# Cross-attention's row of maxima, written by the reduction without a sign change

## The chip, the cores and the metric

The kernel runs on the eight cores of one Trainium2 chip. Cores 0 to 3 compute the first of two batch elements and cores 4 to 7 the second; the four cores of an element compute everything up to the expert layer in the same way and then a quarter of the output's columns each. No core waits for another. The metric is the device time of the slowest core in microseconds, as the median over runs.

## The reference

A Perceiver block on `x` (2 x 512 x 512) with a context of 8192 rows per batch element, in fp32:

```
x = x + cross_attention(layernorm(x), ctx, mask)   # 16 heads of 32, 8192 keys
x = x + self_attention(layernorm(x))               # 16 heads of 64
x = x + expert_ffn(layernorm(x))                   # 8 experts, each takes its 128 best tokens
```

Cross-attention is the part that is changed. Per head it is `softmax(q k^T / sqrt(32)) v` over keys that the mask allows:

```
qm = split(q @ Wq.T + bq); km = split(k @ Wk.T + bk); vm = split(v @ Wv.T + bv)
scores = einsum('bnlh,bnph->bnlp', qm, km) / sqrt(32)
attn = softmax(where(mask, scores, -1e8), axis=-1)
out = einsum('bnlp,bnph->bnlh', attn, vm)
```

## The kernel before

Each core works through stages: normalising rows and projecting queries and keys (up to 244 us), forming the values beside the first maxima (up to 438 us), the heads of cross-attention (up to about 1310 us), then output projection, self-attention, routing and experts. Every engine has an instruction list in program order, written out by hand, and the engines meet at semaphores.

In `cross_attention` the scores are made with the keys on the partitions: one matmul (L558) takes a tile of 128 keys and all 512 queries. It contracts over 98 rows: three times 32 rows of queries and keys split into high and low parts, one row that carries the mask (constant 1 on the queries' side), and one row that subtracts the query's maximum. In this last row the keys' side is a constant 1, stored once to DRAM by `cross_queries` as `scr["ones"]` and loaded into row 97 of the key ring, and the queries' side is minus the maximum. ScalarE then takes the exponential of each score tile (L664) into a ring of eight pairs of tiles.

The maxima are found a head ahead. For each head there are 16 steps (`leading`, L515, on TensorE: four matmuls of 512 keys each; `look`, L697, on VectorE: adds the mask's bias and takes the maximum over 2048 products, into one element of `mx`). `MAXIMA_AT` says at which of the 64 tiles of a head each step stands in the program order. Behind a head's last `look`, VectorE reduces `mx` to `top` (L702) and multiplies by -1 into column 1 of `row` (L704); column 0 of `row` is a constant 1. TensorE's `turn` (L529, eight matmuls of 128 columns at tile 53 of the head before) brings `row` into two rows of a PSUM bank, and ScalarE copies them into the queries' tile (L634).

TensorE's order in a head is: score tiles (L558) through three PSUM banks; three tiles behind them the value matmuls (L574) in groups of three tiles, each with one matmul for the denominators (L576); the maxima steps; at tile 10 the outputs of the head before (`outputs`, L541 and L543, short matmuls of 33 and 1 columns); at tile 53 the next head's `turn`. GpSimd adds pairs of exponentials for the denominators (L685), 20 times a head, and once over the halves (L689). VectorE also divides the outputs (L709 the reciprocal, L711 the product) behind `outputs`. SP issues all transfers, each key quarter once the ring's slot has been scored.

Of the kernel before, what the change touches and what calls it, by code (L numbers as in the profile page):

```python
# [20 lines left out]
P = 128  # L21
# [23 lines left out]
def semaphores_again(nc, ctx, prefix, names):  # L45

    s = {n: nc.alloc_semaphore(f"{prefix}_{n}") for n in names.split()}

    def zero():
        nc.all_engine_barrier()  # L50
        nc.clear_and_free_semaphores(list(s.values()))
        nc.all_engine_barrier()

    ctx.callback(zero)
    return s
# [6 lines left out]
def words(ap):  # L62

    return ap.bitcast(F32)
# [87 lines left out]
def cross_queries(nc, g, xT, ins, scr, w, c, early):  # L152


    with ExitStack() as ctx:  # L155
        s = semaphores(nc, ctx, "q", "early mask ones whi wlo chi bias bias16 prod full hi lo stored")
        m = buffers(nc, ctx, "q", full=([P, NB * KT, BANK], F32),
                    hi=([P, NB * KT, BANK], F32R), lo=([P, NB * KT, BANK], F32R),
                    mask=([P, NB * CTX // P], U8), bias=([P, NB * CTX // P], F32R),
                    bias16=([P, NB * CTX // P], BF16), ones=([P, CTX // P], F32R))  # L160
        block = ctx.enter_context(nc.Block())

        @block.sync
        def _(sp):
            sp.dma_start(m["mask"][:], ins["mask"].rearrange("b (p c) -> (b p) c", c=NB * CTX // P)).then_inc(s["mask"], 16)
            waits = fetch(sp, s["early"], early)
            sp.wait_ge(s["ones"], 1)
            sp.dma_start(scr["ones"].rearrange("o (p c) -> (o p) c", p=P), words(m["ones"][:])).then_inc(s["stored"], 16)
            sp.wait_ge(s["bias"], 1)
            sp.dma_start(scr["maskbias"].rearrange("b (p c) -> (b p) c", c=NB * CTX // P), words(m["bias"][:])).then_inc(s["stored"], 16)  # L170
            sp.wait_ge(s["bias16"], 1)
            sp.dma_start(scr["bias16"].rearrange("b (p c) -> (b p) c", c=NB * CTX // P), m["bias16"][:]).then_inc(s["stored"], 16)
            for n in range(NB * KT):
                sp.wait_ge(s["lo"], n + 1)
                for i, part in enumerate((m["hi"], m["lo"])):
                    sp.dma_start(scr["q"][i, n * P:(n + 1) * P], words(part[:, n])).then_inc(s["stored"], 16)
            sp.wait_ge(s["early"], waits)
            sp.wait_ge(s["stored"], 16 * (3 + 2 * NB * KT))

        @block.tensor  # L180
        def _(pe):
            for n in range(NB * KT):
                b, f = n // KT, n % KT
                for k in range(KT):
                    last = nc.tensor.matmul(g["ps"][:, n, :], w["wq"][:, k, f * P:(f + 1) * P],
                                            xT[:, k, b * S:(b + 1) * S], start=(k == 0), stop=(k == KT - 1))
                last.then_inc(s["prod"], 1)

        @block.vector
        def _(dve):  # L190
            nc.vector.memset(words(m["ones"][:]), 1.0).then_inc(s["ones"], 1)
            dve.wait_ge(s["mask"], 16)
            nc.vector.tensor_scalar(m["bias"][:], m["mask"][:], 1.0, MASKED, ALU.subtract, ALU.mult).then_inc(s["bias"], 1)
            nc.vector.tensor_scalar(m["bias16"][:], m["mask"][:], 1.0, MASKED, ALU.subtract, ALU.mult).then_inc(s["bias16"], 1)
            for i, (lo, raw, hi) in enumerate(((w["wk_lo"], w["wk"], w["wk_hi"]), (w["wv_lo"], w["wv"], w["wv_hi"]))):
                dve.wait_ge(s["whi"], i + 1)
                nc.vector.tensor_tensor(lo[:], raw[:], hi[:].bitcast(F32), ALU.subtract).then_inc(s["wlo"], 1)
            for j in range(2):
                dve.wait_ge(s["chi"], j + 1)
                nc.vector.tensor_tensor(c["lo"][:, j], c["raw"][:, j], c["hi"][:, j].bitcast(F32), ALU.subtract)  # L200
            for n in range(NB * KT):
                dve.wait_ge(s["prod"], n + 1)
                nc.vector.tensor_scalar(m["full"][:, n, :], g["ps"][:, n, :], w["bq"][:, n % KT:n % KT + 1], None,
                                        ALU.add).then_inc(s["full"], 1)
                dve.wait_ge(s["hi"], n + 1)
                nc.vector.tensor_tensor(m["lo"][:, n, :], m["full"][:, n, :], m["hi"][:, n, :].bitcast(F32),
                                        ALU.subtract).then_inc(s["lo"], 1)

        @block.scalar
        def _(act):  # L210
            for hi, raw in ((w["wk_hi"], w["wk"]), (w["wv_hi"], w["wv"])):
                nc.scalar.copy(hi[:], raw[:]).then_inc(s["whi"], 1)
            act.wait_ge(s["early"], 16 * len(early))
            for j in range(2):
                nc.scalar.copy(c["hi"][:, j], c["raw"][:, j]).then_inc(s["chi"], 1)
            for n in range(NB * KT):
                act.wait_ge(s["full"], n + 1)
                nc.scalar.copy(m["hi"][:, n, :], m["full"][:, n, :]).then_inc(s["hi"], 1)
# [111 lines left out]
def cross_attention(nc, g, ins, scr, raw, wv_hi, wv_lo, early):  # L330
# [65 lines left out]
    k_view = scr["k"].rearrange("s (q t) (h r) c -> s q h r t c", q=QUARTERS, h=XH)  # L396
    v_view = scr["v"].rearrange("t h p c -> h p t c")
    with ExitStack() as ctx:
        s = semaphores_again(nc, ctx, "xa", "early ones rows0 rows bias scored p sum_pool sum_dve pv found looked topped maxed turned row folded given out_read inv "
                             "in0 in1 hi lo vprod vout vs0 vs1 q0 q1 qm0 qm1 km0 km1 v00 v01 v10 v11 k0 k1 k2 k3 k4")  # L400
        raw_in, v_stored = (s["in0"], s["in1"]), (s["vs0"], s["vs1"])
        q_in, qm_in, km_in, v_in = (s["q0"], s["q1"]), (s["qm0"], s["qm1"]), (s["km0"], s["km1"]), [[s[f"v{par}{half}"] for half in range(2)] for par in range(2)]
# [8 lines left out]
        def slot_free(index):  # L411
# [4 lines left out]
        m = buffers(nc, ctx, "xa", k=([P, KRING, QLEN], F32R), km=([P, 2, WIDE, BANK], F32R), bias=([P, WIDE, 4, BANK], BF16),  # L416
                    v=([P, 2, TILES, XD], F32), q=([P, 2, S], F32R), qm=([P, 2, S], F32R),
                    p=([P, RING, 2 * BANK], F32), sums=([P, 2, 2 * BANK], F32), ones=([P, XD], F32),
                    mx=([P, QB, WIDE], F32), top=([P, QB], F32), row=([P, QB, 2], F32), o=([P, S], F32), den=([P, 2, QB], F32))


        hi, lo = (m["k"][:, 1:KRING].rearrange("p s c -> p (s c)")[:, i * CTX // 2:(i + 1) * CTX // 2].rearrange("p (b k c) -> p b k c", b=2, k=KT)
# [11 lines left out]
        def _(sp):  # L434
# [26 lines left out]
            for j in range(VT):  # L461
                if j + 2 < VT:
                    sp.wait_ge(s["lo"], j + 1)
                    sp.dma_start(raw[:, j % 2], ins["ctx"][j + 2]).then_inc(raw_in[j % 2], 16)
                if j == 2:
                    load_q(0)
                    load_q(1)
                    load_leading(1)
                    sp.dma_start(words(m["k"][3 * XD + 1:ROWS_K, 0]), scr["ones"][:, 0:QLEN]).then_inc(s["rows0"], 16)
                    load_k(0)  # L470
                sp.wait_ge(s["vout"], (j + 1) * NC4)
                sp.dma_start(scr["v"][j].rearrange("h p c -> p h c"),
                             formed[:, j % 2].rearrange("p h c e -> p h (c e)")).then_inc(v_stored[j % 2], 16)
                if j == VT - 3:
                    for stored in v_stored:
                        sp.wait_ge(stored, 16 * VT // 4)
                    load_v(0, 0)
            sp.dma_start(words(m["k"][3 * XD + 1:ROWS_K, 1:KRING]), scr["ones"].rearrange("o (s c) -> o s c", s=KRING - 1)).then_inc(s["rows"], 16)
            load_k(1)
            load_k(2)  # L480
            for stored in v_stored:
# [210 lines left out]
        def _(dve):  # L692
            def look(n, idx):
                c, qb = idx // QB, idx % QB
                dve.wait_ge(s["found"], n * QUADS + idx + 1)
                products = g["ps"][:, R:R + 4, :].rearrange("p r x -> p (r x)")
                nc.vector.tensor_tensor_reduce(out=products, in0=products, in1=m["bias"][:, c].rearrange("p r x -> p (r x)"),  # L697
                                               scale=1.0, scalar=-3.0e38, op0=ALU.add, op1=ALU.max,
                                               accum_out=m["mx"][:, qb, c:c + 1]).then_inc(s["looked"], 1)
                if idx == QUADS - 1:  # L700
                    dve.wait_ge(s["looked"], (n + 1) * QUADS)
                    nc.vector.tensor_reduce(m["top"][:], m["mx"][:], AX_X, ALU.max).then_inc(s["topped"], 1)  # L702
                    dve.wait_ge(s["topped"], n + 1)
                    nc.vector.tensor_scalar(m["row"][:, :, 1], m["top"][:], -1.0, None, ALU.mult).then_inc(s["maxed"], 1)  # L704

            def give(n):
                dve.wait_ge(s["folded"], n + 1)
# [835 lines left out]
def perceiver_kernel(nc, ins, out):  # L1543
# [3 lines left out]
        "v": nc.dram_tensor("scr_v", [NB * CTX // BANK, XH, P, (BANK // P) * XD], F32).ap(),  # L1547
        "maskbias": nc.dram_tensor("scr_maskbias", [NB, CTX], F32).ap(),
        "bias16": nc.dram_tensor("scr_bias16", [NB, CTX], BF16).ap(),
        "ones": nc.dram_tensor("scr_ones", [1, CTX], F32).ap(),  # L1550
        "sq": nc.dram_tensor("scr_sq", [2, NB, SH * SD, S], F32).ap(),
        "sk": nc.dram_tensor("scr_sk", [2, NB, SH * SD, S], F32).ap(),
    }
# [131 lines left out]
```

## Time and profile before

| | |
|---|---|
| median of 3 runs | 1915.84 us (1915.81 to 1916.71) |
| the profiled execution's own time | 1917.89 us |
| its span, slowest core (core 4) | 1916.1 us |
| spans of the eight cores | 1900.7 to 1916.1 us |
| mean granted TensorE clock, by core | 0.949 to 0.957 |
| busy in core 4's span | TensorE 90%, VectorE 63%, ScalarE 51%, GpSimd 44% |
| core 4, 488 to 1253 us (from turn 1 to turn 15) | TensorE 728.1 us busy, GpSimd 683.8, VectorE 554.9, ScalarE 491.0 |

Times are read from one profiled execution of the slowest core; a time in a row counts from the start of that core's span. A wait is the idle time of an engine ahead of an instruction, put down to what released it last. The granted clock is given as a share of full speed, 1.00 for 2.4 GHz and 0.50 for 1.2 GHz.

### The profile page before, as it was taken

Reading aid. Unit: us, or ns where it says so; the run is one execution under the profiler, and the core shown is the slowest. Engines: PE = TensorE matmul, PEld = TensorE weight load, DVE = VectorE, ACT = ScalarE, POOL = GpSimd, SP = SyncE. Lnnn points to the kernel's source line nnn. Section 1 sums busy time; section 2 is a strip of 40 time slices with the busy share of each in tenths; the row PEclk is TensorE's granted clock in tenths of the full one; section 3 lists DMA queues with packets and bytes.
Section 4 is the critical chain, followed back from the end, with each engine's and each line's share of the span. In section 5 each row is a group of like instructions: output and inputs, shape, how many; then the busy total and the mean of one; then the engine's idle time right before and its main releaser. Section 6 shows DMA issues by size and latency. Waiting matters only on the chain. (4 is left out here: it accounts for less than half of the span.)

```text
span 1916.1 us, 24652 instructions; the slowest of 8 cores (1900.7 to 1916.1 us)
## 1 busy us (share of the span) xinstructions
PE 1727.1 (90%) x9270; PEld 1019.9 (53%) x9270; DVE 1211.6 (63%) x1302; ACT 979.2 (51%) x1565; POOL 835.6 (44%) x398
## 2 busy tenths in 40 slices
PE   4999789999999999999999999997979984499998
PEld 2788567773333333333333333334856663378887
DVE  4576534445777777777777777725438755677776
ACT  2343233335666666666666666673315531166675
POOL 0000000005888898888899988871015511000000
PEclk8999989998999999999999999997989986699999
DMA  5799997558554344545444445311733405069995
GB/s 173 230 274 292 286 206 214 178 171 186 115 111 104 90 92 110 121 105 120 105 105 93 92 107 121 77 50 44 246 99 101 132 1 187 16 198 333 333 329 197
DMA packets 171098, 294.15 MB, mean 154 GB/s; under 512 B 14114, under 2 KB 92578, under 8 KB 157602
## 3 DMA queue, kind: packets, MB, share of 16 engines
q1 hardware_dynamic: 170980, 292.58, 54.8%
q8 instruction: 74, 1.21, 0.3%
q14 instruction: 44, 0.36, 0.1%
HBM read 231.37 MB, written 61.16 MB: 153 GB/s over the span
## 5 line engine op out<-in xcount | busy, mean ns | idle before, releaser
L697 DVE CUSTOM_DVE_ANT_0 ps<-ps,xa_bias 128x2048 f32<-128x2048 f32 x256 | 588.7, 2299 | 279.5 <-PE ps L515 279.5
L685 POOL TENSOR_TENSOR xa_sums<-xa_p,xa_sums 128x1024 f32<-128x1024 f32 x294 | 698.4, 2375 | 79.3 <-ACT xa_p L664 43.5
L664 ACT ACTIVATE xa_p<-ps 128x512 f32<-128x512 f32 x1024 | 543.5, 598 | 266.0 <-PE ps L558 264.3
L574 PE MATMUL ps<-xa_p,xa_v 128*32 128x512 f32 x2048 | 378.3, 614 | 0.0
L576 PE MATMUL ps<-xa_p,xa_ones 128*32 128x512 f32 x704 | 373.9, 614 | 0.0
L558 PE MATMUL ps<-xa_q,xa_k 98*128 98x512 f32 x1024 | 348.1, 439 | 1.0 <-ACT xa_q L634 0.7
L558 PEld LDWEIGHTS ps<-xa_q,xa_k 98*128 98x128 f32 x1024 | 168.3, 190 | 267.5 <-ACT xa_p L664 221.1
L685 POOL TENSOR_TENSOR xa_sums<-xa_p 128x1024 f32<-128x1024 f32 x16 | 38.1, 2381 | 467.7 <-ACT xa_p L664 467.7
L515 PE MATMUL ps<-xa_km,xa_qm 32*128 32x512 f32 x1024 | 130.8, 500 | 23.5 <-DVE xa_mx L697 23.5
L595 PE MATMUL ps<-w_wv_hi,xa_k 128*128 128x512 f32 x512 | 131.6, 400 | 20.3 <-DVE xa_k L716 20.3
L1491 DVE TENSOR_TENSOR ex_w_lo<-m_parts,ex_w_hi 128x2048 fp32r<-128x2048 f32 x64 | 146.0, 2283 | 2.2 <-ACT ex_w_hi L1464 2.2
L515 PEld LDWEIGHTS ps<-xa_km,xa_qm 32*128 32x128 f32 x1024 | 49.2, 182 | 151.5 <-DVE xa_mx L697 129.8
L1464 ACT CAST ex_w_hi<-m_parts 128x2048 fp32r<-128x2048 f32 x64 | 122.8, 1921 | 6.5 <-DMA m_parts<-in_w_down 5.3
L595 PEld LDWEIGHTS ps<-w_wv_hi,xa_k 128*128 128x128 f32 x512 | 95.7, 190 | 45.4 <-DVE xa_k L716 21.1
L574 PEld LDWEIGHTS ps<-xa_p,xa_v 128*32 128x32 f32 x2048 | 53.2, 108 | 112.3 <-issue 82.3
L292 ACT CAST proj_khi<-proj_kfull 128x512 fp32r<-128x512 f32 x64 | 39.6, 623 | 119.5 <-DVE proj_kfull L315 119.5
L650 ACT COPY xa_p<-ps 128x512 f32<-128x512 f32 x64 | 37.1, 588 | 116.2 <-PE ps L595 116.2
L1413 PE MATMUL ps<-ex_w_hi,m_xin_hi 128*128 128x512 f32 x256 | 76.0, 419 | 9.2 <-DVE ex_w_lo L1491 9.2
L716 DVE TENSOR_TENSOR xa_k<-c_raw,xa_k 128x2048 fp32r<-128x2048 f32 x16 | 36.6, 2289 | 71.3 <-ACT xa_k L640 71.3
L271 PE MATMUL ps<-c_hi,w_wk_hi 128*128 128x512 f32 x256 | 69.5, 394 | 12.2 <-PEq L155 12.2
L1022 POOL TENSOR_TENSOR sa_lo<-sa_full,sa_hi 128x1024 fp32r<-128x1024 f32 x16 | 50.7, 3168 | 64.1 <-ACT sa_hi L1157 64.1
L315 DVE SCALAR_TENSOR_TENSOR proj_kfull<-ps,w_bk,c_mask 128x512 f32<-128x512 f32 x64 | 46.6, 748 | 46.7 <-PE ps L271 26.2
(202 smaller groups left out, 2335.8 us busy)
## 6 DMA issues: line engine op xcount, KB each, us to landing
m_parts<-in_w_gate_up SPq DMA_DIRECT2D x64, 1024.0 KB, 7.7
xa_k<-scr_k SPq DMA_DIRECT2D x192, 256.0 KB
c_raw<-in_ctx SPq DMA_DIRECT2D x32, 1024.0 KB, 11.8
xa_km<-scr_k SPq DMA_DIRECT2D x64, 256.0 KB, 5.9
scr_v<-xa_p SPq DMA_DIRECT2D x16, 1024.0 KB, 5.7
xa_v<-scr_v SPq DMA_DIRECT2D x32, 512.0 KB, 8.8
scr_k<-proj_khi SPq DMA_DIRECT2D x15, 1024.0 KB, 10.1
scr_k<-proj_klo SPq DMA_DIRECT2D x15, 1024.0 KB, 14.0
```

The source lines that it names most:

```text
L271: last = nc.tensor.matmul(g["ps"][:, f, :], weights[:, k, f * P:(f + 1) * P], tile[:, j % 2, k, :], start=(n == 0), stop=(n == 3 * KT - 1))
L515: last = nc.tensor.matmul(g["ps"][:, R + r, :], m["qm"][rows, n % 2, qb * P:(qb + 1) * P], m["km"][rows, n % 2, c, :], start=True, stop=True)
L558: nc.tensor.matmul(slot_bank("score", n, tile), keys, m["q"][0:ROWS_K, n % 2, :], start=True, stop=True).then_inc(s["scored"], 1)
L574: nc.tensor.matmul(g["ps"][j * XD:(j + 1) * XD, O, :], m["v"][:, n % 2, tile, :], weights(n, tile), start=(group == 0), stop=(tile + 3 >= ...
L576: nc.tensor.matmul(g["ps"][3 * XD:4 * XD, O, :], m["ones"][:], weights(n, denominator_tile(group)), start=(group == 0), stop=(group == GRO ...
L595: last = nc.tensor.matmul(g["ps"][:, t, :], tile[:, j % 2, k, t * P:(t + 1) * P], weights[:, k, :], start=(n == 0), stop=(n == 3 * KT - 1))
L664: nc.scalar.activation(m["p"][:, pair % RING, tile % 2 * BANK:(tile % 2 + 1) * BANK], g["ps"][:, SCORES + slot_of["score", n, tile] % SBAN ...
L685: nc.gpsimd.tensor_tensor(mine, m["p"][:, pair % RING, :], mine if i > 1 else m["p"][:, (n * PAIRS + on_pool[n][0]) % RING, :], ALU.add).t ...
L697: nc.vector.tensor_tensor_reduce(out=products, in0=products, in1=m["bias"][:, c].rearrange("p r x -> p (r x)"), scale=1.0, scalar=-3.0e38, ...
L1413: last = nc.tensor.matmul(g["ps"][:, GU + n % 2, :], x[:, k, e, :], w[:, k * 2 * PART:(k + 1) * 2 * PART], start=(count == 0), stop=(count ...
L1464: nc.scalar.copy(m["w_hi"][:, n % HIGHS], slot(n)[:, 0:GATE_UP]).then_inc(s["hi"], 1)
L1491: nc.vector.tensor_tensor(m["w_lo"][:, n % 2], slot(n)[:, 0:GATE_UP], m["w_hi"][:, n % HIGHS].bitcast(F32), ALU.subtract).then_inc(s["lo"], 1)
```

## The change

The constant row of the keys becomes -1, and the queries' row holds the maximum itself. VectorE's reduction writes straight into column 1 of `row`, the multiplication by -1 is gone with the buffer `top` and the semaphore `topped`, and `mx` has two halves, used in turn by even and odd heads.

```diff
-            sp.dma_start(scr["ones"].rearrange("o (p c) -> (o p) c", p=P), words(m["ones"][:])).then_inc(s["stored"], 16)
+            sp.dma_start(scr["minus"].rearrange("o (p c) -> (o p) c", p=P), words(m["ones"][:])).then_inc(s["stored"], 16)
...
-            nc.vector.memset(words(m["ones"][:]), 1.0).then_inc(s["ones"], 1)
+            nc.vector.memset(words(m["ones"][:]), -1.0).then_inc(s["ones"], 1)
...
-                    mx=([P, QB, WIDE], F32), top=([P, QB], F32), row=([P, QB, 2], F32), o=([P, S], F32), den=([P, 2, QB], F32))
+                    mx=([P, 2, QB, WIDE], F32), row=([P, QB, 2], F32), o=([P, S], F32), den=([P, 2, QB], F32))
...
-                    sp.dma_start(words(m["k"][3 * XD + 1:ROWS_K, 0]), scr["ones"][:, 0:QLEN]).then_inc(s["rows0"], 16)
+                    sp.dma_start(words(m["k"][3 * XD + 1:ROWS_K, 0]), scr["minus"][:, 0:QLEN]).then_inc(s["rows0"], 16)
...
-                                               accum_out=m["mx"][:, qb, c:c + 1]).then_inc(s["looked"], 1)
+                                               accum_out=m["mx"][:, n % 2, qb, c:c + 1]).then_inc(s["looked"], 1)
                 if idx == QUADS - 1:
                     dve.wait_ge(s["looked"], (n + 1) * QUADS)
-                    nc.vector.tensor_reduce(m["top"][:], m["mx"][:], AX_X, ALU.max).then_inc(s["topped"], 1)
-                    dve.wait_ge(s["topped"], n + 1)
-                    nc.vector.tensor_scalar(m["row"][:, :, 1], m["top"][:], -1.0, None, ALU.mult).then_inc(s["maxed"], 1)
+                    nc.vector.tensor_reduce(m["row"][:, :, 1], m["mx"][:, n % 2], AX_X, ALU.max).then_inc(s["maxed"], 1)
```

## Rows read from the trace of the kernel before

**Rows 1.** The page: busy time, share and instructions of each engine.

```profile
PE 1727.1 (90%) x9270; PEld 1019.9 (53%) x9270; DVE 1211.6 (63%) x1302; ACT 979.2 (51%) x1565; POOL 835.6 (44%) x398
```

**Rows 2.** Windows, one head: length, engines' busy time, clock, DMA share, GB/s.

```profile
492.00:546.00 54.00, 51.39 (x325) 19.34 (x324) 39.45 (x37) 35.06 (x66) 48.66 (x22) 1.00 0.49 107
```

**Rows 3.** Waits: who waited for whom, us in total, times, longest.

```profile
PEld ps L529 <- DVE xa_row L704: 30.1, 15, 2.3
...
PE ps L529 <- DVE xa_row L704: 16.4, 15, 1.4
```

**Rows 4.** Timeline at one turn: start, duration, engine, line, count, idle before.

```profile
704.57 0.60 PE L574 MATMUL ps<-xa_p,xa_v 128*32 128x512 f32 x3
...
704.73 0.17 DVE L702 TENSOR_REDUCE xa_top<-xa_mx 128x4 f32<-128x16 f32 x1
704.93 1.24 DVE L704 TENSOR_SCALAR xa_row<-xa_top 128x4 f32<-128x4 f32 x1
...
706.23 1.04 PE L529 MATMUL ps<-all_ident,xa_row 128*2 128x128 f32 x8 [1.05 <-DVE xa_row L704]
707.19 0.51 PE L558 MATMUL ps<-xa_q,xa_k 98*128 98x512 f32 x1
```

**Rows 5.** Lists of lines 702 and 704: durations in ns, minimum, median, maximum.

```profile
L702 DVE TENSOR_REDUCE xa_top<-xa_mx x16: 169/170/171, 405.5 to 1250.9; 128x4 f32<-128x16 f32 x16
...
L704 DVE TENSOR_SCALAR xa_row<-xa_top x16: 171/1254/1602, 405.7 to 1251.1; 128x4 f32<-128x4 f32 x16
```

**Rows 6.** Timeline: first sign change (VectorE), and the first turn (TensorE).

```profile
405.74 0.17 DVE L704 TENSOR_SCALAR xa_row<-xa_top 128x4 f32<-128x4 f32 x1
...
438.70 1.04 PE L529 MATMUL ps<-all_ident,xa_row 128*2 128x128 f32 x8 [0.68 <-ACT xa_p L650]
```

**Rows 7.** Timelines of GpSimd: adds in progress at the turn, and the head's.

```profile
698.75 7.40 POOL L685 TENSOR_TENSOR xa_sums<-xa_p,xa_sums 128x1024 f32<-128x1024 f32 x3
...
678.58 40.16 POOL L685 TENSOR_TENSOR xa_sums<-xa_p,xa_sums 128x1024 f32<-128x1024 f32 x16 [0.26 <-ACT xa_p L664]
...
721.74 2.39 POOL L685 TENSOR_TENSOR xa_sums<-xa_p 128x1024 f32<-128x1024 f32 x1 [1.64 <-ACT xa_p L664]
```

**Rows 8.** Timeline of TensorE: scores behind a pair of value groups.

```profile
712.15 0.60 PE L574 MATMUL ps<-xa_p,xa_v 128*32 128x512 f32 x3
...
712.69 0.53 PEld L558 LDWEIGHTS ps<-xa_q,xa_k 98*128 98x128 f32 x3 [0.84 <-ACT xa_p L664]
```

**Rows 9.** Timeline of VectorE: reciprocals behind the outputs of three successive heads.

```profile
562.61 0.18 DVE L709 RECIPROCAL xa_den<-ps 128x4 f32<-128x4 f32 x1
...
616.73 0.18 DVE L709 RECIPROCAL xa_den<-ps 128x4 f32<-128x4 f32 x1
...
672.39 0.18 DVE L709 RECIPROCAL xa_den<-ps 128x4 f32<-128x4 f32 x1
```

**Rows 10.** Windows of 0.2 us at edges of falls, core 4; third from last: clock.

```profile
617.00:617.20 0.20, 0.20 (x5) 0.15 (x4) 0.20 (x1) 0.13 (x1) 0.00 (x0) 0.98 1.14 205
620.60:620.80 0.20, 0.20 (x2) 0.00 (x0) 0.00 (x0) 0.20 (x2) 0.00 (x0) 0.98 1.21 287
...
1163.20:1163.40 0.20, 0.20 (x4) 0.12 (x4) 0.20 (x1) 0.16 (x1) 0.00 (x0) 0.81 1.10 182
```

**Rows 11.** Windows and VectorE's timelines of core 0, then of core 2.

```profile
507.13 0.18 DVE L709 RECIPROCAL xa_den<-ps 128x4 f32<-128x4 f32 x1
...
508.00:508.20 0.20, 0.20 (x4) 0.00 (x0) 0.20 (x1) 0.07 (x1) 0.06 (x1) 0.61 1.19 210
...
606.46 0.18 DVE L709 RECIPROCAL xa_den<-ps 128x4 f32<-128x4 f32 x1
...
606.40:606.60 0.20, 0.20 (x2) 0.05 (x1) 0.20 (x3) 0.00 (x0) 0.20 (x1) 0.73 1.02 184
```

**Rows 12.** Timeline of core 1 at its turn of 1029.86, and a window behind it.

```profile
1029.86 1.04 PE L529 MATMUL ps<-all_ident,xa_row 128*2 128x128 f32 x8 [1.39 <-DVE xa_row L704]
...
1031.60:1032.00 0.40, 0.40 (x5) 0.30 (x2) 0.18 (x1) 0.40 (x1) 0.40 (x1) 0.89 0.00 0
```

More of the change, by code:

```diff
@@ L398, in cross_attention @@
     with ExitStack() as ctx:
-        s = semaphores_again(nc, ctx, "xa", "early ones rows0 rows bias scored p sum_pool sum_dve pv found looked topped maxed turned row folded given out_read inv "
+        s = semaphores_again(nc, ctx, "xa", "early ones rows0 rows bias scored p sum_pool sum_dve pv found looked maxed turned row folded given out_read inv "
                              "in0 in1 hi lo vprod vout vs0 vs1 q0 q1 qm0 qm1 km0 km1 v00 v01 v10 v11 k0 k1 k2 k3 k4")
@@ L477, in _ @@
                     load_v(0, 0)
-            sp.dma_start(words(m["k"][3 * XD + 1:ROWS_K, 1:KRING]), scr["ones"].rearrange("o (s c) -> o s c", s=KRING - 1)).then_inc(s["rows"], 16)
+            sp.dma_start(words(m["k"][3 * XD + 1:ROWS_K, 1:KRING]), scr["minus"].rearrange("o (s c) -> o s c", s=KRING - 1)).then_inc(s["rows"], 16)
             load_k(1)
@@ L1549, in perceiver_kernel @@
         "bias16": nc.dram_tensor("scr_bias16", [NB, CTX], BF16).ap(),
-        "ones": nc.dram_tensor("scr_ones", [1, CTX], F32).ap(),
+        "minus": nc.dram_tensor("scr_minus", [1, CTX], F32).ap(),
         "sq": nc.dram_tensor("scr_sq", [2, NB, SH * SD, S], F32).ap(),
```

## The prediction

> **What bounds the kernel now.** I read the page first: TensorE is busy for 90% of the span, and no other engine passes 63% [rows 1]. The change lies in the cross-attention stage, so the question is what TensorE waits for there. The windows by head show it at 51.4 of 54.0 us in a head [rows 2], so this stage is bound by TensorE in its program order, and only its own gaps can be shortened. The table of waits names them [rows 3]. The gap that touches the change is L529, the turning of the maxima's row: TensorE's matmuls stood idle 16.4 us in 15 waits, and its weight loads 30.1 us, both until VectorE's L704. The other gap of this stage, at L515, waits for the maxima scan L697, which the change leaves as it is.
>
> The timeline round one turn shows why [rows 4]. The reduction L702 runs at 704.73 for 0.17 us, and then the sign change L704 takes 1.24 us for 128x4 elements. TensorE has started its last value group at 704.57 and begins the turn at 706.23, 0.06 us after L704 ends (704.93 + 1.24 = 706.17). The list of L704 gives 171 ns as its shortest and 1254 as its median, while L702 has 169 to 171 ns in all 16 [rows 5]. The short one is the first, in the stage's opening, when GpSimd has no work [rows 6]. At the long one GpSimd's running adds reach 698.75 + 7.40 = 706.15 [rows 7]: L704 ends 0.02 us after an add does. I take it that the sign change is held by GpSimd's add, and that the reduction, which runs within the same add, isn't.
>
> **What the change removes.** (1) Sixteen L704 and one semaphore step behind each. Fifteen are on TensorE's path; the first is not, since TensorE comes to that turn 33 us later [rows 6]: 0. (2) What it saves at a turn is bounded by where TensorE is ready itself. Elsewhere the matmul behind a pair of value groups starts 0.54 us after the second group starts (712.15 to 712.69) [rows 8], and the weight loads' idle time there is 0.84 us. The turn could so start at 704.57 + 0.54 = 705.11. The reduction ends at 704.90, and with the 0.06 us of a signal the row is there at 704.96, 0.15 us early. Saved: 706.23 - 705.11 = 1.12 us. Over the 15 turns, from below the matmuls' idle time, 16.4 us; from above the weight loads' less the usual, 30.1 - 15 x 0.84 = 17.5 us. I take 17.
>
> **What it adds or moves, at nothing.** The reduction writes four elements 8 bytes apart instead of 4: its nearest row is 170 ns for 16 read and 4 written. If it took twice that, 0.17 us, 0.15 of it would be covered by the slack above, so 0 to 15 x 0.02 = 0.3 us; the lower end is 0, no shorter path being opened. If it were held as L704 is, all of the 17 would be lost (a rival below). The maxima kept by parity change only where 16 floats lie; the next scan needs matmuls that TensorE only starts behind the turn, at 707.19 at the earliest in [rows 4], so nothing is queued behind the reduction that could start sooner. The constant of -1 is written by the same memset, stored and loaded by the same transfers: 0, under hundreds of us of projection. In the score matmul one of 98 rows has other values: 0.
>
> **What is late next.** GpSimd: from 678.58 it adds 16 times without a gap in 40.16 us, and it starts the next head at 721.74 after 1.64 us of waiting [rows 7]. If a head is 1.12 us shorter, 0.52 us of that remain, so it keeps up; and the ring of eight pairs lies in between. If its cover were gone, a head would be bounded by GpSimd and the saving be at most 1.64 us a head, which is more than is asked. ScalarE is busy 35.1 of 54 us [rows 2]. SP's transfers are issued at counts of scores and move along; DMA is at half [rows 2].
>
> **The clock, which answers the head's length.** Heads aren't equal. L709, which follows each head's outputs (eight short matmuls L541 and L543), starts at 562.61, 616.73 and 672.39 [rows 9]: 54.12 us, then 55.66. In between the granted clock falls from 1.00 to 0.50 (2.4 to 1.2 GHz) for 3.4 us, from 617.19 (0.98 in the 0.2 us before 617.2) to 620.61 [rows 10]. TensorE didn't stop before it; it had run the short matmuls. Such a fall costs 55.66 - 54.12 = 1.54 us. Behind the 14 outputs up to 1219 us this core has four, of which [rows 10] shows the first and the last: 617.19 and 1163.32, each time worked out from the slice in which the clock is between its levels, and in the same way 781.03 and 944.87. The distances are 163.84, 163.84 and 218.45, that is 3, 3 and 4 times 54.61. In between, the heads of 54.12 us slide past by 0.49 each until the outputs again stand where a fall starts. The fall comes from 0.04 us (core 2) to 0.92 us (core 0) behind the start of L709 [rows 11]; the other 34 behind outputs, on all cores, lie between.
>
> Now shorten a head by 1.12 or 1.13. Without a fall it takes 53.0 us, and each such head moves its outputs by 1.61 us against the 54.61, so it leaps over the old slow drift. With a fall it takes 53.0 + 1.54 = 54.54, only 0.07 off 54.61. So once a head has a fall, the next has it at nearly the same offset, and so on until 0.07 a head has used up the band of 0.88 us: up to 12 heads in a row. If a core enters somewhere in the band, it stays for 6 on average. Between two runs I allow two heads without one, as before. That is 14 x 6 / 8 = 10 falls among the 14 heads whose outputs follow one another, instead of 4 or 5: 6 more on the slowest core, 6 x 1.54 = 9.2 us lost. The bounds are wide: all 14 heads (10 more, 15.4 us lost) to none (4 fewer, 6.2 us gained), since 0.05 us in the saving decides how long a run lasts.
>
> **The sum.** -17.0 + 9.2 = -7.8 us on the slowest core. Against the profiled execution's own 1917.89 us (span 1916.1 and 1.8 around it) that is 1910.1. The runs' median, 1915.84, is 2.05 lower, so 1908.0. Behind the stage everything starts earlier by the same amount: nothing there waits for what doesn't shift along.
>
> **A page against it.** The falls come at a TensorE that is busy for the whole 0.2 us of the slice in which they start [rows 10]. The Trainium skill, TensorE: Matmul & The Clock Gate, section "Why this matters for your kernels", ties drops of throughput in mid-kernel to idle gaps between bursts of matmuls. By that rule no head but the turns could lose clock, the length of a head would not matter, and the sum would be -17 alone; the trace disagrees, with four falls on this core and no gap ahead of them. And the same skill, SBUF — State Buffer, section "Who interferes with whom", says that a tensor_scalar may take the port pair that VectorE shares with GpSimd and is then fully blocked by a running instruction, while a tensor_reduce never contends; by that the rival of the held reduction is out. The trace agrees, 1254 against 170 ns.
>
> **The rivals.**
> - A, the forecast: the turn's gap closes, the slowest core has 7 to 12 falls: 3 to 8 more than now: -12.4 to -4.7 us. Chance 0.50.
> - B, the clock gives nothing back: the falls stay at four or so, or get fewer, as the leaps of 1.61 us carry the outputs over the band. -14 to -23 us, most likely -17, 1899. For it: five hundredths in the saving would shorten the runs. Chance 0.27.
> - C, nearly every head has its fall (13 or 14 on the slowest core): -17 + 14.6 = -2.4, 1913.5, no measurable change. For it: the slowest of eight cores is the one with most falls. Chance 0.13.
> - D, the change doesn't do it: the reduction, now the writer of the row, is held by GpSimd's add up to 706.15 as L704 was. Saved is 0.03 us a turn, 0.4 us: 1915.4. Against it: 16 of 16 at 170 ns, all but the first within GpSimd's work. Chance 0.05.
> - E, slower: the clock also falls behind turns. Core 1 had one such fall, at 1031.6 to 1032.0, behind a turn whose wait was 1.39 us instead of 1.05 [rows 12]; the turns' matmuls are short ones too. At 1.54 a fall it decides from (17.0 + 3.8) / 1.54 = 13.5 falls more than now on the slowest core, so with all outputs and four turns or more; with eight turns 17.0 - 18 x 1.54 = 10.7 us slower, 1926.5. Against it: it needs an idle stretch that the change takes away. Chance 0.04.
> - The last 0.01 is for what isn't listed.
>
> **Chances and range.** This kernel's measurement tells 0.2%, 3.8 us. Faster: A, nearly all of it, and B: 0.77; within: C, D and a bit of A: 0.19; slower: 0.04. The range goes from B with the upper saving, 1915.84 - 17.5 = 1898.3, to C's upper end, -16.4 + 15.4 = -1.0, 1914.8. Outside lie B's part with fewer falls, D and E: some 0.17.
>
> **What would show it.** In the profile after: L704 gone; the waits of L529 for VectorE near 0 for matmuls, and weight loads at 0.84 x 15 = 12.6 us or less; L702's successor at 170 ns; heads without a fall at 53.0 us; heads with one at 54.5, in runs. GpSimd's wait at a head's start near 0.5 us. The forecast is wrong if the reduction is held, if GpSimd becomes late (ScalarE waiting for its sums), or if the count of falls is far from 10 on the slowest core.

## The result, and the profile after

The changed kernel takes 1896.03 us in the median against 1916.28 of the kernel before in the same sessions; the ratio is 0.9897, 95% interval 0.9882 to 0.9913, so it is 1.0% faster, 17 to 23 us. (The ratios leave out runs in which a whole die ran at a lower clock, the medians don't.) I had forecast 1908.0 with a range of 1898.3 to 1914.8. The sign was right and the gain is two and a half times what I said, outside the range: the time is that of rival B.

The profiled execution took 1895.74 us, its span is 1894.0 on core 2, and the eight cores lie between 1880.4 and 1894.0. The page's line of engines answers to [rows 1]:

```profile
PE 1721.4 (91%) x9270; PEld 1018.3 (54%) x9270; DVE 1190.3 (63%) x1286; ACT 978.8 (52%) x1565; POOL 837.4 (44%) x398
```

VectorE has the 16 instructions less and 21 us less of work. The timeline at one turn answers to [rows 4], with the list of the reduction behind it ([rows 5]; durations in ns, minimum, median, maximum) and the table of waits ([rows 3]):

```profile
702.60 0.61 PE L574 MATMUL ps<-xa_p,xa_v 128*32 128x512 f32 x3
...
702.78 0.17 DVE L702 TENSOR_REDUCE xa_row<-xa_mx 128x4 f32<-128x16 f32 x1
703.00 0.79 PEld L529 LDWEIGHTS ps<-all_ident,xa_row 128*2 128x2 f32 x8 [0.70 <-DVE xa_row L702]
703.05 1.04 PE L529 MATMUL ps<-all_ident,xa_row 128*2 128x128 f32 x8
704.01 0.19 PEld L558 LDWEIGHTS ps<-xa_q,xa_k 98*128 98x128 f32 x1 [0.22 <-issue]
...
L702 DVE TENSOR_REDUCE xa_row<-xa_mx x16: 170/170/171, 407.1 to 1233.3; 128x4 f32<-128x16 f32 x16
...
PEld ps L529 <- DVE xa_row L702: 10.4, 15, 0.7
```

The reduction is as short as it was, the matmuls of the turns no longer wait for it at all, and from the second value group to the turn it is 0.45 us instead of 1.66.

GpSimd's timeline at the end of a head (to [rows 7]) shows what is left of its slack, 0.36 us of waiting at this head's start instead of 1.64:

```profile
676.63 40.23 POOL L685 TENSOR_TENSOR xa_sums<-xa_p,xa_sums 128x1024 f32<-128x1024 f32 x16 [0.98 <-ACT xa_p L664]
716.94 1.28 POOL L689 TENSOR_TENSOR xa_sums<-xa_sums 128x512 f32<-128x512 f32 x1
718.58 2.39 POOL L685 TENSOR_TENSOR xa_sums<-xa_p 128x1024 f32<-128x1024 f32 x1 [0.36 <-ACT xa_p L664]
```

The heads, read as in [rows 9] from the reciprocal behind each head's outputs (now L707), core 2:

```profile
560.06 0.18 DVE L707 RECIPROCAL xa_den<-ps 128x4 f32<-128x4 f32 x1
...
614.49 0.18 DVE L707 RECIPROCAL xa_den<-ps 128x4 f32<-128x4 f32 x1
...
777.75 0.18 DVE L707 RECIPROCAL xa_den<-ps 128x4 f32<-128x4 f32 x1
...
830.62 0.18 DVE L707 RECIPROCAL xa_den<-ps 128x4 f32<-128x4 f32 x1
```

That is 54.43 us for a head with a fall of the clock and 52.87 for one without. The windows between the same places say so too (columns as in [rows 2]; the clock is third from last), and two windows of 0.2 us catch the starts of the first and the last fall of the run:

```profile
507.42:560.28 52.86, 51.34 (x325) 19.39 (x324) 38.34 (x36) 35.06 (x66) 48.86 (x21) 1.00 0.50 109
560.28:614.71 54.43, 52.91 (x325) 19.80 (x324) 38.35 (x36) 35.07 (x66) 48.86 (x21) 0.97 0.46 103
...
723.56:777.96 54.40, 52.90 (x325) 19.80 (x324) 38.34 (x35) 35.06 (x66) 48.85 (x21) 0.97 0.48 106
777.96:830.84 52.88, 51.35 (x325) 19.40 (x324) 38.35 (x36) 35.06 (x66) 48.84 (x21) 1.00 0.50 110
...
560.40:560.60 0.20, 0.20 (x4) 0.09 (x4) 0.17 (x1) 0.20 (x1) 0.00 (x0) 0.96 0.94 159
...
724.40:724.60 0.20, 0.20 (x8) 0.00 (x0) 0.20 (x1) 0.00 (x0) 0.20 (x1) 0.56 1.17 215
```

The starts are 560.58 and 724.42, 163.84 us apart, three times 54.61: four falls in successive heads, and then, on this core, none behind the nine outputs that follow. The first starts 0.52 us behind its reciprocal (560.06), the fourth 1.08 behind its own (723.34): the outputs move by about 0.19 us a head against the falls. I counted the falls behind the outputs of heads 0 to 13 on all eight cores, 112 places. Before there were 36 (4 or 5 a core); now 14 (2, 3, 4, 0, 1, 0, 3, 1 by core). From all cores, a head without a fall went from 54.13 to 52.89 us (medians), one with a fall from 55.66 to 54.42.

**Where the gain came from.** On the slowest cores, core 4 before and core 2 after, both with four falls behind these outputs, the 22.1 us of the two spans divide as follows.

- The first reciprocal comes at 508.46 and at 507.20, 1.26 us earlier. That can't be put down to the first turn: from core to core it comes between 496.6 and 508.5 us before, and between 494.8 and 507.2 after.
- From there to the last one it is 803.37 us before and 784.43 after, 18.9 us. 13 of the 14 turns in it give 16.4 us: 13 x 1.24, and 0.33 more for the one sign change of 1.60 us.
- The last turn gives 0.45 us alone (from the 14th to the 15th reciprocal it is 50.33 us before and 49.88 after). There GpSimd is late: its last step ends at 1247.38 + 1.28 = 1248.66, and TensorE's outputs, which need its sums, start behind it after 0.50 us of idle time. Before, they had none. In e5 below, where GpSimd has no work there, the same stretch takes 50.8 us with a fall, so 49.3 without one, against 49.9.

```profile
1247.38 1.28 POOL L689 TENSOR_TENSOR xa_sums<-xa_sums 128x512 f32<-128x512 f32 x1
1248.76 0.38 PE L541 MATMUL ps<-all_fold,xa_o 128*128 128x33 f32 x2 [0.50 <-issue]
```

- From the 15th to the last reciprocal it is 42.95 and 40.84 us, 2.1 us. Before, a fall of the clock starts there 5.2 us ahead of the last reciprocal; after, 0.6 us ahead.
- Behind it 1.9 us. From core to core that part takes 598 to 608 us before, so no cause can be named.

The mean of the eight spans fell by 21.5 us. Of that, 14 x 1.24 + 0.5 = 17.8 are the turns. Behind the 14 outputs there are 22 falls less, but behind the fifteenth, which the count leaves out, six cores of the changed kernel have a fall and none before: 16 less in all, 16 x 1.54 / 8 = 3.1 us a core. So most of the gain is the turns, and less of it the clock.

### The profile page after: what moved, and what is told of

The parts are those of the page before. It is cut to its first block and busy times, and to the rows that moved or that the text cites. A ratio compares the mean times of both kernels' runs of the same rounds, so it can differ in the third digit from the quotient of the medians.

```text
span 1894.0 us, 24636 instructions; the slowest of 8 cores (1880.4 to 1894.0 us)
## 1 busy us (share of the span) xinstructions
PE 1721.4 (91%) x9270; PEld 1018.3 (54%) x9270; DVE 1190.3 (63%) x1286; ACT 978.8 (52%) x1565; POOL 837.4 (44%) x398
```

## The experiments

The count of falls is always among the 112 outputs of one profile. It varies between executions of one kernel: three profiles with heads of 52.89 or 52.90 us have 8, 14 and 24. Head lengths are medians over the eight cores. Ratios are to the kernel before on the same chip. By length of a head:

| kernel | head without / with a fall, us | falls of 112 | ratio, 95% interval |
|---|---|---|---|
| before | 54.13 / 55.66 | 36 | 1 |
| no L543 in the outputs (e10) | 52.74 / 54.27 | 30 | 0.9854 (0.9797 to 0.9912) |
| changed | 52.89 / 54.42 | 14 | 0.9897 (0.9882 to 0.9913) |
| changed, again (e11) | 52.89 / 54.43 | 24 | 0.9890 (0.9823 to 0.9957) |
| tensor_scalar behind (e4) | 52.90 / 54.44 | 8 | 0.9905 (0.9881 to 0.9929) |
| 32 columns more (e8) | 52.95 / 54.48 | 26 | 0.9932 (0.9906 to 0.9957) |
| 64 columns more (e2) | 53.01 / 54.53 | 69 | 0.9949 (0.9920 to 0.9979) |
| sign by a reduction (e1) | 53.02 / 54.57 | 98 | 0.9994 (0.9966 to 1.0023) |
| GpSimd idle at the turn (e5) | 53.03 / 54.58 | 97 | none |
| 128 columns more (e3) | 53.12 / 54.64 | 110 | 1.0009 (0.9981 to 1.0037) |
| a score matmul twice (e9) | 53.14 / 54.65 | 101 | 0.9987 (0.9958 to 1.0015) |

e7, whose outputs and falls stand in other places, is told below.

### e1: the sign change kept, by another instruction

```diff
-                    nc.vector.tensor_scalar(m["row"][:, :, 1], m["top"][:], -1.0, None, ALU.mult).then_inc(s["maxed"], 1)
+                    nc.vector.tensor_reduce(m["row"][:, :, 1], m["top"][:].unsqueeze(2), AX_X, ALU.max, negate=True).then_inc(s["maxed"], 1)
```

> The kernel before, with the sign change kept as a second step, but made by a reduction over one element with its result negated, not by a tensor_scalar. Theory H (the sign change was held by GpSimd's running add, and a reduction is not): it takes 0.17 us instead of 1.25 in all 16, and the turn's start moves forward by 1.07 us a head; a head without a fall of the clock takes 53.06 us. Rival S (the cost was the second step itself with its semaphore, whatever the instruction): it stays at 1.25 us, heads at 54.13. For the falls of the clock, theory F (whether a head has one depends on how far its length moves the outputs against the 54.61 us in which falls recur): a head with a fall takes 54.60, so a fall repeats in the next head and so on, 9 to 13 falls a core among 14 outputs, and the time is about 1911. Rival N (their number doesn't depend on the head's length): 2 a core as in the changed kernel, and the time is 2.5 us above it, 1898.5.

1916.00 us, ratio 0.9994 (0.9966 to 1.0023): no change, although each turn starts 1.1 us earlier. The list of the line, the wait for it, and windows of two successive stretches of a head's length on core 7:

```profile
L704 DVE TENSOR_REDUCE xa_row<-xa_top x16: 157/158/159, 407.2 to 1252.1; 128x4 f32<-128x4 f32 x16
...
PEld ps L529 <- DVE xa_row L704: 13.3, 15, 0.9
...
611.00:665.50 54.50, 52.99 (x326) 19.66 (x324) 38.51 (x36) 35.01 (x67) 48.75 (x22) 0.97 0.48 107
665.50:720.00 54.50, 52.98 (x325) 19.68 (x324) 38.51 (x36) 35.00 (x67) 48.68 (x22) 0.97 0.47 105
```

The two-step form isn't what cost the time, the tensor_scalar was: 158 ns in all 16 instead of 1254. And 98 of 112 outputs have a fall, 10 to 14 a core, where I said 9 to 13 and 1911. Of the 15 x 1.11 = 16.7 us saved at the turns, these falls take back (98 - 36) x 1.54 / 8 = 11.9 us on the mean core, and eight more behind the fifteenth output, where before had none, 1.5. The last 3 us I can't assign; the ratio's interval is 11 us wide.

### e5: GpSimd without work at the turn

This is the kernel before, in which GpSimd adds only ten pairs a head and is idle at the turn. The kernel leaves the other pairs out of the denominators. A second change of the diff keeps the count of adds that ScalarE waits for in step.

```diff
-    on_pool = [others if n < XH - 1 else others[0::2] for n in range(XH)]
+    on_pool = [others[:10] if n < XH - 1 else others[0::2] for n in range(XH)]
...
```

> The kernel before, tensor_scalar and all, but GpSimd adds only the first ten of its 21 pairs in heads 0 to 14, so that it is idle at the turn (the other pairs are left out of the denominators). Theory H: L704 takes 0.17 us in all 16, as in the opening of the stage where GpSimd has no work, and the turn starts about 1.07 us earlier. Rival: it is ScalarE, TensorE or a transfer that slows it; then it stays at 1.25. Theory F: the head without a fall is then 53.0 us, as with the sign change by a reduction, so 9 to 14 falls a core and no gain over before: 1908 to 1916.

```profile
L704 DVE TENSOR_SCALAR xa_row<-xa_top x16: 170/170/172, 412.2 to 1256.2; 128x4 f32<-128x4 f32 x16
```

This is the same instruction as before, at 170 ns in all 16: it was GpSimd's add that held it. By the Trainium skill, SBUF — State Buffer, section "Who interferes with whom", a tensor_scalar can be fully blocked while a GpSimd instruction runs and a tensor_reduce can't; e1 and e5 agree, 158 and 170 ns against 1254. The falls are 97, as with the other kernel of 53.0 us. Its profiled execution took 1926.79 us against a median before of 1921.95, where I had said 1908 to 1916. Without an interval I say of the time only that no gain shows.

### e4: the held instruction behind the turn's row

```diff
...
                     nc.vector.tensor_reduce(m["row"][:, :, 1], m["mx"][:, n % 2], AX_X, ALU.max).then_inc(s["maxed"], 1)
+                    dve.wait_ge(s["maxed"], n + 1)
+                    nc.vector.tensor_scalar(m["spare"][:, n % 2], m["row"][:, :, 1], -1.0, None, ALU.mult)
```

> The changed kernel with a sign change by tensor_scalar behind the reduction, into a spare tile that nobody reads, so off TensorE's path. Theory H: it is held as before, 1.1 to 1.3 us or whatever is left of GpSimd's add, in 15 of 16, and costs nothing, since VectorE's next scan starts 2.06 us later: time as the changed kernel, within 2 us, if the held instruction ends before that scan. Rival: a held instruction costs GpSimd or VectorE time elsewhere, and the time rises by over 4 us.

1899.67 us, ratio 0.9905 (0.9881 to 0.9929), the changed kernel's within the intervals. VectorE's timeline at a turn:

```profile
701.24 0.17 DVE L702 TENSOR_REDUCE xa_row<-xa_mx 128x4 f32<-128x16 f32 x1
701.44 1.25 DVE L704 TENSOR_SCALAR xa_spare<-xa_row 128x4 f32<-128x4 f32 x1
703.47 2.30 DVE L697 CUSTOM_DVE_ANT_0 ps<-ps,xa_bias 128x2048 f32<-128x2048 f32 x1 [0.78 <-PE ps L515]
```

It is held for 1.25 us as ever (1233 ns in the median of 16), and 0.78 us of idle time still lie between it and the next scan. Here, where nobody waits for its result, the hold costs nothing that shows.

### e2, e8 and e3: the turn made longer by 64, 32 and 128 columns

```diff
                 out = slot_bank("turn", n)
+                nc.tensor.matmul(out[3 * XD:ROWS_K, 0:64], m["row"][:, 0, :], g["ident"][:, 0:64], start=True, stop=True)
```

> The changed kernel with one more matmul of 64 columns in each turn, which writes the first query block's columns once more. It lengthens a head by about 0.13 us, to 53.02, the length that my forecast assumed. Theory F: 9 to 11 falls a core instead of the 1.75 of the changed kernel, so 1.9 us of added work and 11 to 14 us of slow clock: 1909. Rival N: 2 falls a core, 1898.

> The changed kernel with one more matmul of 32 columns in each turn: a head of about 52.95 us, between the changed kernel's 52.89 (14 falls on eight cores) and 53.01 (69 falls). Theory F: 25 to 50 falls on eight cores, median 1900 to 1906. Rival N: as the changed kernel, 14 falls, 1897.

> The same with 128 columns: about 0.25 us a head, 53.14. Theory F: a head with a fall takes 54.68, 0.07 over 54.61 where the one with 64 columns is 0.05 under it, so runs of falls again, 9 to 12 a core, 1911. Rival N: 2 falls a core, 1900.

e2 gives 1911.44 us, e8 1904.75, e3 1916.76. Windows of core 5 of e2, a head with a fall and one without, then three neighbouring heads of core 1 of e3:

```profile
611.71:666.27 54.56, 53.03 (x327) 19.92 (x326) 38.35 (x37) 35.07 (x66) 48.49 (x22) 0.97 0.49 106
1157.12:1210.09 52.97, 51.43 (x327) 19.51 (x326) 38.34 (x37) 35.06 (x66) 48.84 (x22) 1.00 0.47 107
```

```profile
555.81:610.47 54.66, 53.13 (x327) 19.96 (x326) 38.34 (x37) 35.10 (x66) 48.77 (x22) 0.97 0.46 105
610.47:665.10 54.63, 53.12 (x327) 19.95 (x326) 38.34 (x36) 35.10 (x66) 48.51 (x22) 0.97 0.48 106
665.10:719.79 54.69, 53.16 (x327) 19.95 (x326) 38.35 (x37) 35.09 (x66) 49.08 (x22) 0.97 0.47 106
```

e2 has the head length on which my forecast was built. It has 69 falls, 4 to 13 a core, 11 on its slowest core, where I had said 10. Its matmul adds 15 x 0.12 = 1.8 us, and the ratio rises by 0.0052, 10 us: the other 8 are clock, (69 - 14) x 1.54 / 8 = 10.6 by the mean core. e3 keeps the fall in nearly every head, 110 of 112, where I had said 9 to 12 a core and 1911 us, and all of the change's gain is gone, for 3.5 us of added work. e8 has 26 falls, within what I had said, but the changed kernel has had 24, and the two ratios' intervals touch: e8 by itself shows no step.

How the outputs come back to a fall can be read on core 2 of e2. It has falls at 664.83 and, three heads later, at 825.26, here the two slices in which they start and the two heads without one between them:

```profile
664.80:665.00 0.20, 0.20 (x8) 0.00 (x0) 0.20 (x1) 0.00 (x0) 0.20 (x1) 0.58 1.28 228
825.20:825.40 0.20, 0.20 (x4) 0.00 (x0) 0.20 (x1) 0.09 (x1) 0.04 (x1) 0.65 1.21 197
...
718.27:771.30 53.03, 51.50 (x327) 19.51 (x326) 38.35 (x37) 35.07 (x66) 48.85 (x22) 1.00 0.48 108
771.30:824.34 53.04, 51.50 (x327) 19.50 (x326) 38.35 (x36) 35.07 (x66) 48.84 (x22) 1.00 0.51 111
```

The distance is 160.43 us, which is no multiple of 54.61. Less one 54.61 it leaves 105.82 us for two heads without a fall. Two heads of 53.01 take 0.20 us more, and that carries the outputs back to a fall at once. Two of 52.95 (e8) take 0.08 more, and several pairs can go by before a fall; two of 52.89 take 0.04 less, and in both profiles of the changed kernel outputs that have left stay out up to the 14th (in e4, of 52.90, two cores came back). This was worked out from the traces afterwards, and no run was made to test it.

### e9: the same length, added elsewhere

```diff
-                nc.tensor.matmul(slot_bank("score", n, tile), keys, m["q"][0:ROWS_K, n % 2, :], start=True, stop=True
+                bank = slot_bank("score", n, tile)
+                if tile == 30:
+                    nc.tensor.matmul(bank, keys, m["q"][0:ROWS_K, n % 2, :], start=True, stop=True)
+                nc.tensor.matmul(bank, keys, m["q"][0:ROWS_K, n % 2, :], start=True, stop=True
```

> The changed kernel with tile 30's score matmul issued twice, a full-width matmul of 512 columns far from turn and outputs: a head of 53.11 us, as with the 128 columns at the turn (53.12, 110 falls). Theory F (the length alone counts): 100 or more falls behind outputs on eight cores, 1913 to 1917. Rival T (the short matmuls added at the turn bring the falls): 14 falls as in the changed kernel, and 14 x 0.22 = 3 us over it, 1899.

1918.55 us, ratio 0.9987 (0.9958 to 1.0015), 101 falls: the falls as expected, the time 1.6 us above what I had said. A full-width matmul in the middle of the head does the same as a short one at the turn. So at this length it is the length of the head, not what fills it.

### e7 and e10: the stretch of short matmuls itself

In e7 the two halves of the outputs stand behind the scores of tile 9 and behind the maxima's step of tile 11:

```diff
-    TURN_AT, OUT_AT = (53, BEHIND), (10, BEFORE)
+    TURN_AT, OUT_AT, OUT_END = (53, BEHIND), (9, BEFORE), (11, BEFORE)
...
-                            outputs(n - 1)
+                            outputs(n - 1, range(2))
+                        if (tile, place) == OUT_END and n > 0:
+                            outputs(n - 1, range(2, QB))
```

> The changed kernel with the outputs' short matmuls in two halves: two query blocks behind the scores of tile 9, two behind the maxima's step of tile 11, so that three stretches of full-width matmuls (1.3 us) stand between. Theory F says that the falls come from this stretch of short matmuls; with it broken, they come in fewer heads (0 to 1 a core, against 1.75), the head stays at 52.9 +- 0.1, and the time is 1891 to 1896. Rival: the amount of short work counts, broken or not; then the falls follow the head's length as before, and if the split makes a head 0.1 longer they are 8 or more a core and the time above 1905.

1934.52 us, ratio 1.0075 (1.0052 to 1.0098): slower than before. TensorE's timeline between the halves, and a window within a fall, on core 5:

```profile
563.45 0.36 PE L543 MATMUL ps<-xa_ones,xa_sums 128*128 128x1 f32 x2
563.67 0.71 PE L559 MATMUL ps<-xa_q,xa_k 98*128 98x512 f32 x2
565.06 0.51 PE L515 MATMUL ps<-xa_km,xa_qm 32*128 32x512 f32 x4 [0.68 <-DVE xa_mx L700]
565.50 0.41 PE L541 MATMUL ps<-all_fold,xa_o 128*128 128x33 f32 x2
...
621.40:628.00 6.60, 6.60 (x27) 2.19 (x27) 2.74 (x4) 1.58 (x3) 3.62 (x2) 0.50 0.72 162
```

I had not seen that the outputs stood where they cover VectorE's scan. With only half of them ahead of the maxima's step, TensorE waits 0.68 us for it, and a head without a fall is 0.9 us longer. Each core has 8 to 10 falls where I had said 0 to 1, and most of them, 47 of 68, last 6.8 us instead of 3.4. Neither theory had that, and no run shows why they last longer.

e10 leaves L543 out of heads 0 to 14, and with it GpSimd's part of the denominators.

```diff
+                parts = parts if n == XH - 1 else []
...
-                    nc.tensor.matmul(out[:, qb * P:qb * P + XD + 1], m["o"][:, at], g["fold"][:], start=True, stop=False)
+                    last = nc.tensor.matmul(out[:, qb * P:qb * P + XD + 1], m["o"][:, at], g["fold"][:], start=True, stop=n < XH - 1)
```

> The changed kernel with the eight one-column matmuls of GpSimd's sums (L543) left out of the outputs of heads 0 to 14, so that the stretch of short matmuls is about 0.9 us instead of 1.8 (the denominators lack GpSimd's part). A head takes 52.0 us. If the falls need the whole stretch of short matmuls: none behind outputs, on any core, whatever the head's length, and the time is 15 x 0.9 + 1 x 1.54 to 4 x 1.54 = 15 to 20 us below the changed kernel, 1877 to 1882. If half the stretch is enough: at least 20 falls on eight cores and 1885 or more.

1898.31 us, ratio 0.9854 (0.9797 to 0.9912), 30 falls, heads of 52.74 us, not 52.0. TensorE's timeline on core 0:

```profile
555.09 0.98 PE L542 MATMUL ps<-all_fold,xa_o 128*128 128x33 f32 x8
555.90 0.48 PE L559 MATMUL ps<-xa_q,xa_k 98*128 98x512 f32 x1
557.06 0.51 PE L515 MATMUL ps<-xa_km,xa_qm 32*128 32x512 f32 x4 [0.68 <-DVE xa_mx L698]
```

The same 0.68 us of waiting takes the place of the matmuls left out. So the experiment replaced short matmuls by idle time and removed neither the falls nor much of the length. The question whether half of the stretch would be enough stays open. So does a claim that the prediction shares: that the short matmuls make the clock fall. The falls stand behind them in every profile, but neither e7 nor e10 took them away cleanly. All falls behind e10's outputs last 3.4 us, so the 0.68 us of waiting alone isn't what makes e7's longer.

### e11: the changed kernel again

> The changed kernel itself, once more, for a second count of its falls and its time beside the kernel before on this chip: heads of 52.89 us, 5 to 30 falls on eight cores, 1893 to 1900 us.

e11 gave 1910.52 us, where I had said 1893 to 1900, but on a chip where the kernel before takes 1929.44: the ratio is 0.9890, as it was. It has 24 falls where the first profile had 14, at the same 52.89 us. My reading, not tested, is that their number depends on where an execution first meets one.

## Why the prediction was wrong

The step that failed is the clock's term: 6 more falls on the slowest core, 9.2 us lost. There were none more, four before and four after.

- **What bounds the stage, and what the change removes**: right. The sign change was held by GpSimd's add (e5: 170 ns without it; e4: 1.25 us at this turn although nobody waits), and the reduction isn't (170 ns in 16 of 16), so rival D is out. The page of the Trainium skill that I had set beside it agrees.
- **The saving at a turn**: a term of the sum that was mis-sized, by little. I took 1.12 us a turn, 17 in all, with 17.5 as the upper bound; the head lengths say 1.24 at 14 turns and 0.45 to 0.5 at the last, 17.8 in all. I had measured TensorE's own earliest start of the turn by the spacing ahead of a score matmul, 0.54 us, whose weight load has 128 columns. The turn's has 2, and it follows at 0.40 us, its matmul at 0.45. The weight loads' idle time of 0.70 us, not 0.84, is the same miss.
- **How long a run of falls lasts**: the mechanism was right, the size wrong. A head with a fall takes 54.42 us, not 54.54, so its outputs slip by 0.19 us against 54.61 instead of 0.07. Starts of falls were seen from 0.0 us (e9) to 1.11 (e1) behind the reciprocal, a band a little wider than my 0.88, so a run can last up to 5 or 6 heads instead of 12. The longest seen is four in the first profile and five in e11.
- **Two heads without a fall between two runs**: this step failed outright, and more hangs on it than on the runs' length. With runs of half of 5 heads and two heads between them my own formula would still have given 14 x 2.5 / 4.5 = 8 falls a core; measured are 14 on eight cores, and two cores have none in 14. I had carried the two heads over from heads of 54.12 us without a reason. By 54.61 us alone, heads that fall short of it by 1.61 would be back only after 34. e2 shows that falls can also stand 160.43 us apart, and by that outputs come back from heads of 53.01 us after two, which is my number by luck, and don't from heads of 52.89.
- e2, at my head length, has 8.6 falls a core, 11 on the slowest, and 1911 us. That is what the forecast describes, so the clock's answer to the length is there, and 0.12 us a head decide it. The rule of the Trainium skill that I had weighed (TensorE: Matmul & The Clock Gate, "Why this matters for your kernels"), by which it takes idle gaps, gave -17 and so came nearer to the time, but not by its reason: e3 has no more waiting than the changed kernel (54.66 - 53.13 = 1.53 us in a head against 52.86 - 51.34 = 1.52) and 110 falls.
- **GpSimd late next**: right in the heads that follow one another, where I said 0.52 us of its wait would remain and 0.36 did. At the last outputs, which I had not looked at, it is late by 0.50 us, and that turn saves 0.8 us less than the others.
- **The sum** with the measured terms is -17.8 and no more falls on the slowest core, against -22.2 between the two profiled executions' own times and -20.3 between the medians. The 2.5 us between it and the medians have no term here. Of the profiles' 4.4, 2.1 lie ahead of the last reciprocal, where the clock falls later than before, and the rest ahead of and behind the stage, where cores differ by more.
- **Rival B** had given -17 as its likeliest, at a chance of 0.27, and its own reason was that five hundredths in the saving would shorten the runs. It was twelve. **C** is what e3 shows, and **E** didn't happen: no core had a fall behind one of the 15 turns in the changed kernel.

The range was too narrow below: its lower end took the upper bound of the saving from a spacing that wasn't the turn's, and left the cases of fewer falls outside.

## What to carry to other kernels

A tiny VectorE instruction whose durations range from 170 to 1600 ns may be held by another engine's work; here there were two ways out, a form that isn't held (e1, 158 ns) and a place where nobody waits (e4). Where TensorE's loop has a stretch of short matmuls in each round, look at the clock round by round before costing anything in that loop. If it falls in some rounds, a saving or an addition of a tenth of a microsecond a round can be worth five or six times its own size: e2's 1.8 us of work cost 10 us, e3's 3.5 cost 21. A gain measured in such a loop belongs to that length; e1 saves 90% of what the change saves at the turns and gains nothing. And when a forecast needs the number of rounds without a fall, take it from how the rounds move against the falls, not from the rounds before the change.

## What the runs showed of the hardware that I had not expected

- The effect of a head's length on the clock is steep, and longer isn't always worse: 52.89 us gives 8 to 24 falls in 112, 53.01 gives 69, 53.12 gives 110, and 54.12 gives 36. In time that is 0.9897, 0.9949, 1.0009 and 1 of before.
- A fall can last 6.8 us instead of 3.4 (e7, 47 of 68), and in the one shown TensorE is busy all through: 6.60 us in a window of 6.60, at a clock of 0.50.
- The eight L543 of one column cost TensorE next to nothing where they stand: without them a head is 0.15 us shorter (e10), since TensorE then waits 0.68 us for the scan.
